# Graph attention layer: attention weights formed transposed, in units of 452 nodes by 128 neighbours for all three heads

**Trace summary.** The page is one execution under the profiler, slowest core; times in us unless marked ns, Lnnn a source line. Parts: engine busy times, 40 slices in busy tenths (PEclk is TensorE's granted clock), DMA queues, the critical chain, the costliest instruction groups (busy, mean ns, idle before and its releaser), DMA issues. The chain is left out here.

```text
span 1441.5 us, 23832 instructions
## 1 busy us (share of the span) xinstructions
PE 1301.6 (90%) x8006; PEld 1129.3 (78%) x8006; DVE 1118.7 (78%) x1871; ACT 773.2 (54%) x1284; POOL 382.1 (27%) x120
## 2 busy tenths in 40 slices
PE   5799999389999999999999999999869999759995
PEld 5788888378888888888888888888758888737884
DVE  5566666699999999999999999999546666665666
ACT  2566666346656665666656666665333332235664
POOL 1000000244444444444444444443000000030323
PEclk9999999689999999999999999999979999979998
DMA  6244445111111111111111111111251110020001
GB/s 224 99 166 170 175 175 183 62 40 41 49 45 44 44 44 44 44 44 44 44 44 44 44 44 44 44 44 45 77 190 45 44 44 22 1 74 0 15 29 37
DMA packets 24586, 97.49 MB, mean 68 GB/s; under 512 B 3170, under 2 KB 11106, under 8 KB 18914
## 3 DMA queue, kind: packets, MB, share of 16 engines
q10 hardware_dynamic: 10560, 66.53, 12.8%
q1 hardware_dynamic: 10370, 19.44, 4.0%
q0 software_dynamic: 3616, 11.01, 2.3%
HBM read 85.44 MB, written 11.53 MB: 67 GB/s over the span
## 5 line engine op out<-in xcount | busy, mean ns | idle before, releaser
L1166 PE MATMUL a_psO<-h_mov,a_wt_hi 128*128 128x512 f32 x1344 | 515.8, 417 | 36.9 <-DVE a_wt_lo L1042 36.9
L811 POOL TENSOR_TENSOR a_w<-a_w,a_ring 128x2816 f32<-128x2816 f32 x41 | 294.7, 7188 | 402.8 <-ACT a_w L857 402.8
L1167 PE MATMUL a_psO<-h_mov,a_wt_lo 128*128 128x256 f32 x1344 | 376.4, 280 | 0.0
L864 ACT CAST a_wt_hi<-a_psW 128x512 fp32r<-128x512 f32 (+1 forms) x384 | 210.8, 549 | 295.0 <-PE a_psW L1151 294.6
L1166 PEld LDWEIGHTS a_psO<-h_mov,a_wt_hi 128*128 128x128 f32 x1344 | 253.8, 189 | 87.0 <-DVE a_wt_lo L1042 42.1
L1042 DVE TENSOR_TENSOR a_wt_lo<-a_psW,a_wt_hi 128x512 fp32r<-128x512 f32 (+1 forms) x384 | 234.1, 618 | 35.6 <-ACT a_wt_hi L864 33.7
L1167 PEld LDWEIGHTS a_psO<-h_mov,a_wt_lo 128*128 128x128 f32 x1344 | 255.2, 190 | 0.0
L1151 PE MATMUL a_psW<-ident,a_w 128*128 128x128 f32 x1408 | 218.0, 274 | 13.5 <-DVE a_w L1126 13.5
L985 DVE CUSTOM_DVE_ANT_0 a_w<-mask,logit 128x1408 f32<-128x1408 bf16 x126 | 206.8, 1643 | 0.0
L1151 PEld LDWEIGHTS a_psW<-ident,a_w 128*128 128x128 f32 x1408 | 169.8, 141 | 28.7 <-DVE a_w L1126 13.6
L853 ACT ACTIVATE a_w<-a_w,a_nmx 128x1408 f32<-128x1408 f32 (+1 forms) x128 | 183.8, 1436 | 11.2 <-DVE a_nmx L1019 11.2
(11 more groups left out here) (241 smaller groups left out, 2183.0 us busy)
## 6 DMA issues: line engine op xcount, KB each, us to landing
a_ring<-in_adj_t ACTq DMA_DIRECT2D x20, 1408.0 KB, 5.9
a_ring<-in_adj_n ACTq DMA_DIRECT2D x20, 1408.0 KB, 5.9
a_ring<-in_gru_w SPq DMA_DIRECT2D x4, 768.0 KB, 5.8
a_ring<-in_adj_t SPq DMA_DIRECT2D x2, 1408.0 KB, 6.5
normedT_scratch<-n_hT POOLq DMA_DIRECT2D x11, 256.0 KB, 2.5
a_ring<-in_adj_n SPq DMA_DIRECT2D x2, 1408.0 KB, 6.4
r_x<-in_x_tiles SPq DMA_DIRECT2D x1, 2816.0 KB, 11.3
supportT_scratch<-s_sT POOLq DMA_DIRECT2D x21, 128.0 KB, 2.2
```

Source lines behind the costliest of these rows:

```text
L811: pool.tensor_tensor(w, w, a_ring[:, k // HEADS], ALU.mult).then_inc(w_pool, 1)
L864: act.copy(wt_hi[:, (k * NG + gi) % WR, 0:n], psW[:, (k * NG + gi) % TR, 0:n]).then_inc(hi_done, 1)
L1166: pe.matmul(psO[:, k % 2, :], wt_hi[:, slot, c], h_mov[:, j, :], start=(j == 0), stop=False)
L1167: last = pe.matmul(psO[:, k % 2, 0:D], wt_lo[:, slot, c], h_mov[:, j, 0:D], start=False, stop=False)
```

**Timings so far.**

| what | value |
|---|---|
| median of 3 runs | 1443.28 us (1440.35 to 1443.71) |
| span of the profiled execution | 1441.5 us (its time is the span that the page shows) |
| PE (TensorE) busy | 1301.6 us, 90% |
| DVE (VectorE) busy | 1118.7 us, 78% |
| ACT (ScalarE) busy | 773.2 us, 54% |
| POOL (GpSimd) busy | 382.1 us, 27% |
| 330 to 1180 us: PE, DVE, ACT, POOL busy | 803.3, 733.3, 470.5, 287.8 us |
| granted TensorE clock, 330 to 1180 us | 0.99 of full speed |
| granted TensorE clock, 260 to 300 us | 0.57 of full speed |

**Task.**

```python
N, H, HEADS = 2708, 256, 3
def _gat_head(h, node_adj, edge_adj, W, a):
    hW = h @ W
    hp = (node_adj > 0) @ hW
    hm = (node_adj < 0) @ hW
    e_plus = leaky_relu(concatenate([hp, hm], axis=1) @ a)[:, 0]
    e_minus = leaky_relu(concatenate([hm, hp], axis=1) @ a)[:, 0]
    att = where(edge_adj > 0, e_plus[None, :], -9e15)
    att = where(edge_adj < 0, e_minus[None, :], att)
    att = softmax(att, axis=1)
    return att * edge_adj @ hW
...
# both adjacencies are adj with its diagonal taken out
node_support = adj @ h
edge_output = gru_cell(node_support, h, ...)
edge_support = (_gat_head(head 0) + _gat_head(head 1) + _gat_head(head 2)) / 3
node_output = gru_cell(edge_support, h, ...)
# then x + de * edge_output + dn * node_output, and a feed-forward layer of two experts with a layer norm
```

**Patch.** The attention stage is written anew; the old one is kept as `signed_attention_stage`, inside branches that are entered only where negative entries exist. The new stage goes through six chunks of 452 nodes, each with 22 units of 128 neighbours. A unit holds the neighbours as rows and three heads by 452 nodes as columns (1356), so nothing is transposed. An exponential is formed as Sigmoid(e - maximum - 18). The adjacency comes in a transposed layout prepared on the host (`adj_f`). The row maxima and the denominators are still found in the layout of before, with 2708 columns, 66 (tile, head) pairs: those of the first four tiles ahead of the first chunk, those of the next chunk's tiles among the units of a chunk. Maxima and denominators are stored to HBM and read back spread over all partitions. The products have the weights' high and low parts as moving data, 452 columns, and the tile of h as stationary data.

```diff
+CW = 452
+NCK = 6
+TG = 4
+SHIFT = 18.0
...
             norm_stage(...)
             support_stage(...)
+            attention_stage(nc, shared, adj_f, adj_n, ...)
             signed_stage(...)
-            attention_stage(nc, shared, adj_n, ...)
+            signed_attention_stage(nc, shared, adj_n, ...)
...
+    WS = 4
+    SS = 2
+    AS = 4
+    LATE = 2
...
+    def maxima_at(c, j):
+        step = 4 if c == 0 else 5
+        for q, t in enumerate(tiles_of(c + 1)):
+            for hd, at in enumerate((0, 1, 3) if c == 0 else (0, 2, 4)):
+                if j == step * q + at:
+                    return t, hd
...
+        @block.gpsimd
+            def shift_maxima(t, hd):
+                pool.wait_ge(m_done, HEADS * t + hd + 1)
+                pool.tensor_tensor(nms[:, t, hd:hd + 1], nm[:, t, hd:hd + 1], shift[:], ALU.add).then_inc(shifted, 1)
...
+        @block.scalar
+            def sums(t, hd):
+                m = HEADS * t + hd
+                act.wait_ge(shifted, m + 1)
+                act.activation(masked(m), masked(m), ACT.Sigmoid, bias=nms[:, t, hd:hd + 1], scale=-1.0,
+                               accum_out=z[:, t, hd:hd + 1]).then_inc(x_done, 1)
+            def exps(n):
...
+                for hd in range(HEADS):
+                    last = act.activation(w[:, s % WS, hd], nm_row[c % 2][:, hd], ACT.Sigmoid, bias=ecol[:, j, hd:hd + 1])
+                last.then_inc(e_done, 1)
+            def high(s):
+                q = split_no[s]
+                act.wait_ge(w_done, s + 1)
+                if q >= SS:
+                    act.wait_ge(mm_done, split_items[q - SS] + 1)
+                act.copy(w_hi[:, q % SS], w[:, s % WS]).then_inc(hi_done, 1)
...
+            for t in tiles_of(0):
+                for hd in range(HEADS):
+                    sums(t, hd)
...
+            for c in range(NCK):
+                for j in range(NT):
+                    if j == LATE and c:
+                        high(scaled_no(c - 1, 0))
+                        high(scaled_no(c - 1, 1))
+                    high(unit_no(c, j))
+                    if NT * c + j + 2 < UNITS:
+                        exps(NT * c + j + 2)
+                    if maxima_at(c, j):
+                        sums(*maxima_at(c, j))
+                    if j == LATE + 3 and c:
+                        result(c - 1)
...
+        @block.vector
+            def maxima(t, hd):
+                m = HEADS * t + hd
+                if hd == 0 and t:
+                    masks(t)
+                dve.wait_ge(mask_done, t + 1)
+                before = 2 if m < HEADS * TG else 1
+                if m >= before:
+                    dve.wait_ge(x_done, m - before + 1)
+                dve.memset(carrier[:, m % 2:m % 2 + 1], 0.0)
+                dve.tensor_tensor_reduce(masked(m), mask[:, 0:N], nlogit[:, hd, 0:N], 1.0, 3.0e38,
+                                         ALU.add, ALU.min, nm[:, t, hd:hd + 1]).then_inc(m_done, 1)
+            def weights(n):
...
+                dve.wait_ge(e_done, n + 1)
...
+                dve.tensor_tensor(w[:, s % WS], w[:, s % WS], a, ALU.mult).then_inc(w_done, 1)
+            def scaled(c, d):
...
+                dve.wait_ge(mm_done, unit_no(c, NT - 1) + 1)
+                dve.wait_ge(rs_row_here, 16 * (c + 1))
+                dve.tensor_tensor(w[:, s % WS], psA[:, HEADS * d:HEADS * (d + 1), 0:CW], rs_row[:],
+                                  ALU.mult).then_inc(w_done, 1)
+            def low(s, tail=False):
+                q = split_no[s]
+                dve.wait_ge(hi_done, q + 1)
...
+                dve.tensor_tensor(w_lo[:, q % SS], w[:, s % WS], w_hi[:, q % SS].bitcast(F32),
+                                  ALU.subtract).then_inc(lo_done, 1)
...
+            for c in range(NCK):
+                for j in range(NT):
+                    n = NT * c + j
+                    if j + 1 == LATE and c:
+                        scaled(c - 1, 0)
+                        low(unit_no(c, j))
+                        scaled(c - 1, 1)
+                        low(scaled_no(c - 1, 0))
+                        weights(n + 1)
+                        low(scaled_no(c - 1, 1))
+                    elif n + 1 < UNITS:
+                        weights(n + 1)
+                        low(unit_no(c, j), j == NT - 1)
+                    if maxima_at(c, j):
+                        maxima(*maxima_at(c, j))
...
+        @block.tensor
+            def products(c, j):
+                s = unit_no(c, j)
+                pe.wait_ge(lo_done, split_no[s] + 1)
+                q = split_no[s] % SS
+                for d in range(KD):
+                    if j == 0 and c:
+                        pe.wait_ge(w_done, scaled_no(c - 1, d) + 1)
+                    high, low = slice(d * P, (d + 1) * P), slice(D + d * P, D + (d + 1) * P)
+                    sums = [psA[:, HEADS * d + hd, 0:CW] for hd in range(HEADS)]
+                    for hd in range(HEADS):
+                        last = pe.matmul(sums[hd], h_mov[:, j, high], w_hi[:, q, hd], start=(j == 0), stop=(j == NT - 1))
+                    if j == NT - 1:
+                        continue
+                    for hd in range(HEADS):
+                        pe.matmul(sums[hd], h_mov[:, j, high], w_lo[:, q, hd], start=False, stop=False)
+                    for hd in range(HEADS):
+                        last = pe.matmul(sums[hd], h_mov[:, j, low], w_hi[:, q, hd], start=False, stop=False)
+                last.then_inc(mm_done, 1)
```

More of the change, by code:

```diff
@@ L43 @@
 assert N - TAIL <= CROWS and COPIES * CROWS <= P and COPIES == HEADS
+CW = 452
+NCK = 6
+TG = 4
+SHIFT = 18.0
+assert NCK * CW >= N and all((min(CW * (c + 1), N) - 1) // P < TG * (c + 1) for c in range(NCK))
 F32 = mybir.dt.float32
@@ L72, in build @@
     eminus_dram = nc.dram_tensor("eminus_scratch", (HEADS, NP), F32, kind="Internal").ap()
+    nm_dram = nc.dram_tensor("maximum_scratch", (HEADS, NP, 1), F32, kind="Internal").ap()
+    rs_dram = nc.dram_tensor("denominator_scratch", (HEADS, NP, 1), F32, kind="Internal").ap()
     with ExitStack() as keep:
@@ L87, in build @@
                 ident=ident, eps=eps,
+                sT_out=keep.enter_context(nc.semaphore("sT_out")),
+                hT_out=[keep.enter_context(nc.semaphore(f"hT_out{u}")) for u in range(2)],
                 notid=sb("notid", [P, 2, P], F32, graph),
@@ L168, in norm_stage @@
         wa_copied = sem("n_wa_copied")
-        hT_out = [sem(f"n_hT_out{u}") for u in range(2)]
+        hT_out = sh["hT_out"]
+        sh["norm_semaphores"] = [x_here[0].num, wa_copied.num]
         block = ctx.enter_context(nc.Block())
@@ L380, in support_stage @@
         bcast_done = sem("s_bcast_done")
-        sT_out = sem("s_sT_out")
+        sT_out = sh["sT_out"]
         neg_here = sem("s_neg_here")
@@ L386, in support_stage @@
         negsum_done = sem("s_negsum_done")
+        first_off = sem("s_first_off")
+        sh["support_semaphores"] = [diag_off.num, first_off.num]
         block = ctx.enter_context(nc.Block())
@@ L390, in _ @@
         def _(sp):
[L392 to L398, removed]
+            sp.wait_ge(masks_done, NT - 1)
+            sp.wait_ge(lo_done, NT - 1)
+            sp.wait_ge(neg_done, NT - 1)
+            sp.dma_start(a_ring[:, 0], adj_n[0]).then_inc(adj_here, 16)
             sp.wait_ge(sT_done, NT)
@@ L446, in results @@
                 act.copy(sT[:], psT[:, 0:D].rearrange("p (k n) -> p k n", k=KD)).then_inc(sT_done, 1)
-                act.copy(logit[:, :, bass.ds(t * P, P)],
-                         psB[:, 0:HEADS * P].rearrange("p (c n) -> p c n", c=HEADS)).then_inc(bcast_done, 1)
+                act.mul(logit[:, :, bass.ds(t * P, P)],
+                        psB[:, 0:HEADS * P].rearrange("p (c n) -> p c n", c=HEADS), -1.0).then_inc(bcast_done, 1)
             def turn(t, u, more, load_more):
@@ L502, in post @@
                 dve.tensor_tensor(s[:], psS[:, u, 0:D], half[:], ALU.add).then_inc(s_done, 1)
+                dve.wait_ge(e_done, t + 1)
+                dve.tensor_copy(ecol[:, bass.ds(t, 1)].rearrange("p o c -> p (o c)"), e1[:])
             def turn(t, u):
@@ L517, in _ @@
             first = a_ring[:, 0, 0:P]
-            dve.tensor_tensor(first, first, notid[:, 0], ALU.mult).then_inc(sh["diag_off"], 1)
-            dve.wait_ge(sh["diag_off"], 1)
-            dve.tensor_scalar(sh["mask"][:], a_ring[:, 0], 0.0, NEG_INF, ALU.is_equal,
+            dve.tensor_tensor(first, first, notid[:, 0], ALU.mult).then_inc(first_off, 1)
+            dve.wait_ge(first_off, 1)
+            dve.tensor_scalar(sh["mask"][:, 0:N], a_ring[:, 0, 0:N], 0.0, -NEG_INF, ALU.is_equal,
                               ALU.mult).then_inc(sh["mask_done"], 1)
@@ L724, in attention_stage @@
[L724 to L735, removed]
@@ L759, in attention_stage @@
[L759 to L767, removed]
+        w_nat = sb("b_w", [P, SPI, NP], F32)
+        mask = sh["mask"]
+        a_here = sem("b_adj_here")
+        diag_off = sem("b_diag_off")
```

(192 more changed lines are left out.)

329 lines of the change are left out of this document (288 added, 41 removed).

**Forecast.** Serial VectorE and ScalarE queues were taken to bound the attention stage: 500 us maximum turns, 273 plain turns, 55 start, 85 borders, masks and tail, about 910, 130 more than before; clock perhaps 10 more. Forecast 1580 us, between 1515 and 1645.

**Outcome.** The edit cost 20.8% of the run time.

The changed kernel takes 1742.66 us in the median of four runs (1739.86 to 1745.37), beside 1443.49 us for the kernel before on the same chip. The ratio is 1.208 (95% interval 1.206 to 1.210). The profiled execution has a span of 1743.7 us.

What follows compares the result with a forecast made beforehand.

Steps and rivals of the forecast that it cites:

- TensorE would stop bounding the stage, except in the last chunk: Attention stage: with 1408 transposes removed, all 2520 matmuls take about 520 us, so TensorE limits only the last chunk.
- a unit's 18 matmuls take 3.7 us: Attention units on TensorE: a matmul of 452 columns costs about 0.21 us, a unit's 18 matmuls 3.7 us.
- the work is serial in turns with a maximum: Attention stage: high part, low part, maximum, GpSimd's shift and sum run one after another before the next high part.
- With hops that is about 9.2 us: Serial turn with a maximum, hops between engines included: about 9.2 us, for 54 maxima 500 us.
- About 55 us before TensorE starts: Start of the attention stage: first twelve maxima, their way through HBM and the first unit cost about 55 us.
- Borders, masks, plain turns and tail: Rest of the attention stage: 78 plain turns of about 3.5 us, 273 us; masks, five chunk borders and tail, about 85 us.
- TensorE's lower granted clock would add some 10 us: Attention stage: TensorE, idle over half of most turns, may get less than its full clock, adding some 10 us.
- The way to the other side: Attention stage: both engines overlap and VectorE's busy time sets it, about 1385 us; any faster outcome was given chance 0.08.

Runs made afterwards that it cites:

- all three edits: The changed kernel with sums queued a turn later, the shift on VectorE and the denominators not stored (so the scales are wrong): 1515.49 us.

**Why the prediction was wrong.**

The main cause of the 299 us is the order of work in ScalarE's and VectorE's queues. A turn is the work of one unit, from the start of a high part to the start of the next. In 54 of the 132 turns the sum over a tile's 2708 weights is queued right behind the sigmoids of the same turn in which VectorE finds its maximum, and ahead of the next high part. ScalarE then waits for high part, low part, maximum and shift to be done one after another, and VectorE waits for the sum. Moving just the sum to the end of the next turn, with every instruction kept, took the kernel from 1742.7 to 1590.0 us. Leaving out all maxima, masks and sums behind the first chunk's, with their loads and stores, took it to 1344.5 us, so they cost 398 us, where their work on VectorE in the loop is 54 maxima of 2.98 us and 18 masks of 1.57 us, 189 us.

The Trainium skill says in "PSUM — Partial Sum Buffer", section "Engine vs sequencer instructions", that the queues of ScalarE, VectorE and GpSimd are strict FIFO. The traces agree: a high part whose weights VectorE had finished at 602.4 us, and whose buffer TensorE had left at about 606 us, started at 610.9 us, when the sum ahead of it had ended.

Point by point:

- That TensorE would stop bounding the stage, except in the last chunk: held. It waited for low parts in the turns with a maximum. A plain turn, one without a maximum, took 2.91 us between two turns with one, which is ScalarE's high part and three sigmoids. Only where several plain turns follow one another, behind the last maximum above all, did a turn take TensorE's 3.69 us.
- That a unit's 18 matmuls take 3.7 us: held, with 3.69 us.
- That the work is serial in turns with a maximum, and that the kernel is slower for it: held. The direction was right, with 137 us forecast over 1443 and 299 measured.
- "With hops that is about 9.2 us": this step failed, by size. The median turn took 10.25 us and the mean 11.27, so that 54 turns took 609 us instead of 500. Of these 609 us, 28 are the 18 masks, which the forecast had counted with the borders; like for like it was 581 us, 81 too many. The parts of VectorE and ScalarE were within 0.3 us of the forecast. The shift on GpSimd was the mis-sized term: it and all the hops were given some 0.6 us together, and in 45 of the 54 turns the shift alone took 1.45 us, beside VectorE's multiplication by the adjacency, which had begun just before it. In five others it took 0.19 us but first stood 6 to 9 us behind GpSimd's wait for a tile from HBM, in turns of 15.1 to 18.4 us. With the shift put on VectorE none of these long turns was left, the median turn took 8.97 us and the kernel 1640.8 us, 102 us less. A small instruction that two engines wait for has to be priced by its queue and its neighbours, not by its size.
- "About 55 us before TensorE starts": 86 us were measured (264.9 to 350.9). At VectorE's pace of 3.1 us the twelve first maxima take 37 of the 55. In the trace VectorE waits for ScalarE's sums, the sums wait for GpSimd's shifts, and these stand behind GpSimd's waits of 7 to 8 us for adjacency tiles; then the maxima need 13 us through HBM, from the last shift at 331.1 us to the first sigmoid at 344.2 us.
- Borders, masks, plain turns and tail, forecast at 358 us together, took 390 without the masks and 418 with them. The plain turns are no part of this excess: of the 89 intervals from high part to high part without a sum, 72 took 2.9 to 3.8 us, 3.34 in the mean, where 3.5 were forecast. The borders between chunks were underrated: 16 intervals, nearly all at the borders, took 133 us together, and in three of them ScalarE waited 9.9 to 10.8 us for the next chunk's maxima from HBM. With the maxima and sums behind the first chunk's left out, the kernel took 1344.5 us, where plain turns and 12 us a border gave about 1305 us.
- That TensorE's lower granted clock would add some 10 us: it was 0.75 to 0.78 in the first four chunks, 0.85 in the fifth and 0.90 in the last. That it isn't the main limit is shown by the runs that reordered or shortened the waits, which left the matmuls alone and saved up to 227 us. How many us it costs was not measured by itself; the mean granted clock rose in these runs too, from 0.84 to 0.89 with all three edits, so a part of their gain may be the clock's.
- The way to the other side, that both engines overlap and the stage goes by VectorE's busy time (1385 us), didn't happen. Even with the sum a turn later, the shift on VectorE and the denominators' stores left out, the kernel took 1515.5 us.

Added to the forecast of 1580 us, the excess of the turns with a maximum (81 us), of the start (31 us) and of the rest (60 us) comes to the measured time within 10 us. The range to 1645 us allowed for none of the three to be off by much, and all were off to the same side.

**What to carry to other kernels.**

When one engine's step depends on another's in the same turn of a software pipeline, follow the queues across the turn: a late step that blocks the queue makes the work of both engines add up instead of overlapping, and queueing it one turn later can take much of that back (153 of 299 us here, with no instruction added). Price every small step of such a chain with what stands ahead of it in its queue and what runs beside it. Price the bookkeeping that a new form of the main work needs, too: here the maxima, masks and sums cost 398 us, and without them the kernel took 98 us less than the one before, which does take its own.

**What the runs showed of the hardware.**

- GpSimd's addition on 128x1 took 0.19 us alone and 1.45 us where VectorE's 128x1356 multiplication of two SBUF operands had begun just before. In one turn it ended at 608.31 us, 0.05 us after that multiplication's end at 608.26 us, and in all 45 such turns 0.05 to 0.16 us after it. The Trainium skill's "SBUF — State Buffer", section "Who interferes with whom", says that a VectorE instruction with two SBUF inputs contends with a GpSimd instruction that reads SBUF, and calls the ports that they share an exclusive lock; the trace agrees.
- Stores of scattered 4-byte values are slow for their size. In the changed kernel those of the maxima (384 values, 1.5 KB) landed in 9.4 us in the median, a store of 256 KB in the layer norm stage in 2.5 us. It doesn't take other traffic to slow them: from 331.2 to 339.0 us the DMA engines were 3% busy, and the read that waits for such a store was still issued 7.9 us after it, as the sync engine's timeline shows.

```profile
331.15 0.38 SPq L819 DMA_DIRECT2D maximum_scratch<-a_nms  x1
339.02 0.38 SPq L827 DMA_DIRECT2D a_ring<-maximum_scratch  x1
```

- TensorE came out of an idle time of 11.6 us at the lower of its two clock levels (1.2 GHz): the granted clock was 0.50 from 600.75 to 603.20 us and 1.00, the higher level (2.4 GHz), from 604.20 to 606.00 us. Three matmuls of 452 columns took 1.13 us from start to start at the lower level and 0.61 us at the higher one, as in these rows of the changed kernel.

```profile
600.75 1.50 PE L1092 MATMUL a_psA<-a_w_hi,h_mov 128*128 128x452 f32 x3 [11.60 <-DVE a_w_lo L1049]
602.04 1.33 PE L1096 MATMUL a_psA<-a_w_lo,h_mov 128*128 128x452 f32 x3
603.17 1.17 PE L1098 MATMUL a_psA<-a_w_hi,h_mov 128*128 128x452 f32 x3
604.19 0.78 PE L1092 MATMUL a_psA<-a_w_hi,h_mov 128*128 128x452 f32 x3
604.80 0.77 PE L1096 MATMUL a_psA<-a_w_lo,h_mov 128*128 128x452 f32 x3
```
